# A vision tower with routed experts: loads, ranks, a table load, a bank and the last values in another order

### Which function is being tuned?

```python
h = silu(patches @ W1 + b1) @ W2 + b2
h = h + attention(layernorm(h), q, k, v, o)          # per image, 36 x 36, causal
xf = layernorm(h)
logits = gelu(xf @ gw1 + gb1, approximate=False) @ gw2 + gb2
topk_w, topk_idx = top_k(softmax(logits), 2)
out = mlp(xf, Ws1, bs1, Ws2, bs2)                    # shared expert, gelu by tanh
for e in range(8):
    out = out + gates[:, e:e+1] * mlp(xf, We1[e], be1[e], We2[e], be2[e])
return h + out
```

### Which lines change?

In the load queue the second chunk of patches goes ahead of the second token weights and two rows, and the small constants move from ScalarE's queue to this one. On TensorE, in one step, a transpose goes behind an embedding part; in the last but one attention step the values' projection goes ahead of other work; the last output projection goes ahead of the second logits; each routing step does its ranks first, and the shared hidden layers are split in halves around them. On VectorE slots are made before the next choice and not after it. ScalarE loads the gelu table with a tiny activation after the last exponential. The fourth shared chunk writes bank 6, and the second rows transpose goes ahead of the first up projection.

```diff
+def out_bank(j):
+    return 6 if j == EARLY - 1 else 5 - j % 2
...
             for k in range(KP):
                 load(w1[:, k, :], a["w1"][:, k, :], f"first{k}_in")
+            load_patch(1)
             load(w2, a["w2"], "w2_in")
             load(b2r, a["rows"][:, 0:D].broadcast_to([P, D]), "b2_in")
             load(v_row[:], a["rows"][:, D:2 * D], "vrow_in")
-            load_patch(1)
+            load(const[:, 0:SMALL], a["const"][:, 0:SMALL], "const_in")
             load(wqk, a["wqk"], "wqk_in")
...
                     embed_part(second)
-                    norm1_t(TOKEN_IN[s])
+                    if s > 1:
+                        norm1_t(TOKEN_IN[s])
...
                 embed_part(last)
+                if s == 1:
+                    norm1_t(TOKEN_IN[s])
                 values(s - 1)
...
+                if s == GROUPS - 2:
+                    keys_or_values(s)
                 if s != GROUPS - 3:
                     hidden_ahead(s - LATE, 1)
                 values(s - 1)
                 if s - 1 in PROJECT_IN:
                     norm2_t(PROJECT_IN[s - 1])
-                keys_or_values(s)
+                if s != GROUPS - 2:
+                    keys_or_values(s)
...
             norm2_t(TT - 2)
+            project(TT - 1)
             route_logits(1)
-            project(TT - 1)
...
+                if j == EARLY - 1:
+                    pe.wait_ge(S["be1_ready"], 1)
+                    pe.wait_ge(S["table_steps"], 1)
...
             def route_small(i):
+                rank(i - 4)
                 route_logits(i - 2)
                 logits_t(i - 3)
-                rank(i - 4)
...
-            for i in range(2):
-                shared_hidden(i)
-                route_small(CK + i)
+            for half in range(2):
+                shared_hidden(0, half)
+            route_small(CK)
+            shared_hidden(1, 0)
+            route_small(CK + 1)
+            shared_hidden(1, 1)
+            rank(CK - 2)
+            logits_t(CK - 1)
             shared_out(0)
-            logits_t(CK - 1)
-            rank(CK - 2)
-            shared_hidden(2)
             rank(CK - 1)
...
             for i in range(1, EARLY - 1):
+                for half in range(2):
+                    shared_hidden(i + 1, half)
                 shared_out(i)
-                shared_hidden(i + 2)
+            for half in range(2):
+                shared_hidden(EARLY, half)
...
             rows_t(Group(4, 0, 0, TILES))
             shared_out(EARLY - 1)
+            rows_t(Group(4, 0, 1, TILES))
...
                 act_exp(s)
+                if s == GROUPS - 1:
+                    nc.scalar.activation(warm[:], cols[:, 0:1], ACT.Gelu)
+                if s == GROUPS - 2:
+                    act_keys_or_values(s)
...
-            for i in range(CK + 1):
-                if i >= 2:
-                    slots(i - 2)
-                if i < CK:
-                    choose(i)
+            for i in range(CK):
+                if i >= 1:
+                    slots(i - 1)
+                choose(i)
```

More of the change, by code:

```diff
@@ L872, in logits_t, with shared_hidden @@
                 last.then_inc(S["logitt_done"], 1)
[L874 to L881, removed]
+            def shared_hidden(j, half):
+                if half == 0:
+                    if j == 0:
+                        pe.wait_ge(S["ws1_in"], 16)
+                        pe.wait_ge(S["gelu_done"], CK - 1)
+                    if j == 1:
+                        pe.wait_ge(S["gelu_done"], CK)
+                    wait(pe, S["shgelu_done"], j - 1)
+                at = shared_bank(j)
+                last = hidden(j, ws1, (bank[at], bank[at + 1]), range(2 * half, 2 * half + 2))
+                if half == 1:
+                    last.then_inc(S["sh_done"], 1)
             def rank(j):
@@ L900, in shared_out @@
                     for c in range(CH):
-                        b = 5 - j % 2 if j < CK - 1 else 5 - i
+                        b = out_bank(j) if j < CK - 1 else 5 - i
                         last = mm(bank[b][:, i * D:(i + 1) * D], gh[j % 2][:, c, i * P:(i + 1) * P],
@@ L946, in rows_t @@
                 if G.is_number(1):
-                    pe.wait_ge(S["acc_ready"], EARLY)
+                    pe.wait_ge(S["acc_ready"], EARLY - 2)
                 pe.wait_ge(S[f"xe{u4}_in"], 16 * G.use(4))
@@ L977, in step_d @@
                     up(at(1))
-                if at(0).exists and not at(0).is_number(0):
+                if at(0).exists and not at(0).is_number(0) and not at(0).is_number(1):
                     rows_t(at(0))
@@ L992, in _ @@
                 if i + 1 < CK:
-                    shared_hidden(i + 1)
+                    for half in range(2):
+                        shared_hidden(i + 1, half)
                 shared_out(i)
@@ L1105, in step_a @@
                     act_xn2t(PROJECT_IN[s - 1])
-                act_keys_or_values(s)
+                if s != GROUPS - 2:
+                    act_keys_or_values(s)
             def load(dst, src, s):
@@ L1115, in _ @@
             load(cols[:], a["cols"], "cols_in")
-            load(const[:, 0:SMALL], a["const"][:, 0:SMALL], "const_in")
             act.wait_ge(S["cols_in"], 16)
@@ L1429, in dve_shared @@
                 r = resid[:, j * 2 * D:(j + 1) * 2 * D]
-                V.tensor_tensor(r, bank[5 - j % 2][:, :], r, ALU.add).then_inc(S["acc_ready"], 1)
-            for i in range(CK + 1):
-                if i >= 2:
-                    slots(i - 2)
-                if i < CK:
-                    choose(i)
+                V.tensor_tensor(r, bank[out_bank(j)][:, :], r, ALU.add).then_inc(S["acc_ready"], 1)
+            for i in range(CK):
+                if i >= 1:
+                    slots(i - 1)
+                choose(i)
                 if i == 0:
```

### What did one profiled run look like?

One profiled execution on the slowest core, in us unless ns is written; L12 is line 12 of the kernel. 1 busy time (PEld: TensorE's weight loads), 2 busy tenths in 40 slices (PEclk: granted clock), 3 DMA queues, 4 the chain that ended last, 5 costly groups with the idle time before them and its releaser, 6 DMA issues.

```text
span 498.9 us, 13880 instructions
## 1 busy us (share of the span) xinstructions
PE 483.6 (97%) x4735; PEld 425.0 (85%) x4736; DVE 258.3 (52%) x695; ACT 198.6 (40%) x509; POOL 207.0 (41%) x273
## 2 busy tenths in 40 slices
PE   7999999999999999998899988999999999999997
PEld 4887888888888888887677878999999999999886
DVE  1546775776667677666445681333333333333293
ACT  1133444354335445446644432343343343343221
POOL 1223565656466546545277750322322322322100
PEclk9999999999999999999999999999999999999999
DMA  8932002490000000000843342222222222221493
GB/s 260 278 87 66 1 10 59 123 407 5 1 1 3 1 3 3 2 3 1 340 191 110 110 167 63 64 79 73 64 73 76 64 81 69 64 79 39 131 356 115
DMA packets 36882, 46.45 MB, mean 93 GB/s; under 512 B 11233, under 2 KB 32770, under 8 KB 36450
## 3 DMA queue, kind: packets, MB, share of 16 engines
q1 hardware_dynamic: 31106, 34.37, 21.5%
q0 software_dynamic: 3792, 10.51, 6.1%
q10 hardware_dynamic: 1936, 0.92, 0.7%
HBM read 31.70 MB, written 14.08 MB: 92 GB/s over the span
## 4 chain that ended last, share of the span: by engine, by line
PE 89%; DVE 3%; SPq 2%; DMA 2%; issue 2%; ACT 1%; POOL 0%; DVEq 0%
PE low L960 15%; PE high L971 15%; PE high L613 10%; PE low L718 9%; PE bank L557 6%; PE low L654 6%; PE bank L902 5%; PE high L679 4%; PE low L710 3%; PE bank L587 3%; PE low L668 3%; PE low L696 2%; PE bank L718 2%; PE bank L950 2%; DMA arena<-in_patch 2%
## 5 line engine op out<-in xcount | busy, mean ns | idle before, releaser
L1699 POOL DMA_INDIRECT away<-routed,etok x43 | 48.8, 1134 | 123.0 <-DVE routed L1546 123.0
L960 PEld LDWEIGHTS low<-routed,arena 128*128 128x128 f32 x688 | 83.5, 192 | 2.9 <-issue 0.8
L960 PE MATMUL low<-routed,arena 128*128 128x128 f32 x688 | 83.8, 275 | 0.6 <-ACT routed L1165 0.6
L971 PE MATMUL high<-arena,routed 128*128 x344 | 81.2, 380 | 0.0
L971 PEld LDWEIGHTS high<-arena,routed 128*128 128x128 f32 x344 | 62.1, 190 | 6.7
L1173 ACT ACTIVATE routed<-low,be1c 128x128 f32<-128x128 f32 x172 | 49.0, 368 | 21.1 <-issue 19.3
L1546 DVE TENSOR_TENSOR routed<-high,arena 128x256 f32<-128x256 f32 x43 | 18.3, 425 | 75.2 <-PE high L971 75.2
L613 PE MATMUL high<-x_all,wattn 128*128 128x216 f32 (+1 forms) x264 | 50.9, 343 | 0.0
L1165 ACT COPY routed<-bank 128x256 f32<-128x256 f32 x43 | 16.0, 372 | 77.3 <-PE bank L950 77.3
L613 PEld LDWEIGHTS high<-x_all,wattn 128*128 128x128 f32 x264 | 45.7, 190 | 0.3
L557 PE MATMUL bank<-arena,tokw 128*128 128x256 f32 x168 | 42.6, 382 | 0.0
(11 more groups left out here) (165 smaller groups left out, 783.5 us busy)
## 6 DMA issues: line engine op xcount, KB each, us to landing
routed<-slots SPq DMA_DIRECT2D x43, 132.0 KB, 2.2
we<-in_we SPq DMA_DIRECT2D x1, 4096.0 KB, 16.4
arena<-in_we SPq DMA_DIRECT2D x1, 4096.0 KB, 13.5
we<-away SPq DMA_DIRECT2D x9, 256.0 KB, 5.4
arena<-away SPq DMA_DIRECT2D x9, 256.0 KB, 5.9
out_acc<-resid SPq DMA_DIRECT2D x8, 256.0 KB, 6.4
slots<-pad SPq DMA_DIRECT2D x8, 132.0 KB, 1.8
ws<-in_ws SPq DMA_DIRECT2D x2, 512.0 KB, 6.9
```

The costliest lines, as they stand in the source:

```text
L960: last = mm(bank[2 + G.par][:, c * P:(c + 1) * P], up_w[G.par][:, k, c * P:(c + 1) * P], xe_t[G.par][:, k, :], start=k == 0, stop=k == CD - 1)
L971: last = mm(bank[6 + G.par][:, 0:D], ehid_t[G.par][:, c, :], we2[:, ds(e * (CH * D) + c * D, D)], start=c == 0, stop=c == CH - 1)
L1699: G_.indirect_dma_start(out=away, out_offset=bass.IndirectOffsetOnAxis(ap=etok[G.r][:, 0:1], axis=0), in_=eout[G.r][:, :], in_offset=None) ...
```

### How fast was the old version?

| what | before |
|---|---|
| median of 3 runs | 501.6 us (500.24 to 501.91) |
| profiled execution, its time | 500.74 us |
| its span | 498.9 us |
| TensorE matmul busy | 483.6 us (97%) |
| VectorE, ScalarE, GpSimd busy | 258.3, 198.6, 207.0 us |
| granted TensorE clock | full in all 40 slices |
| DMA over the first 32 us | 7.06 MB; 280 to 380 GB/s in most slices between 4 and 24 us |
| a choice of two tiles on VectorE | 275.38 to 277.33 us |
| the four indirect scatters of a chunk | one every 1.27 us, back to back at 272 us and after |
| totals of the ranks on TensorE | 283.82 us |
| first load of gathered rows issued | 298.05 us |

### What happened to the run time?

Change in run time: -1.4%.

The changed kernel takes 494.34 us (median of 4 runs, 494.27 to 494.43) against 501.71 us (500.24 to 501.91): 7.4 us less, a ratio of 0.9859 with a 95% interval of 0.984 to 0.9878. Its profiled execution took 494.38 us, with a span of 492.5 us.

A forecast was written before the change was run, and what follows sets the result against it. TensorE was taken as the bound, busy 483.6 of 498.9 us, so only idle time could be won. Terms of 3.1 + 2.3 + 0.5 - 0.8 gave 5.1 us, less a little for overlap: 497.0 us, range 495.0 to 499.3.

The forecast's parts named there:

- all 2.3 us go: At the first gathered rows: scatters start some 2.9 us and pads some 3 us sooner, removing the whole 2.3 us wait.
- the second logits wait 1.6 us: Before the second logits: a 0.9 us projection fills part of TensorE's 1.6 us wait, for a gain of 0.8 us.
- placing the second patches ahead of 385 KB of other loads: At the start: patches come about 1.4 us sooner at 330 GB/s, against a TensorE wait of 2.2 us.
- two waits for a choice: In routing, with half a shared chunk between two steps: TensorE waits twice about 0.4 us, minus 0.8 us.
- The rival in which ranks first would stall TensorE by 0.7 us at every step: Routing steps: about 0.7 us lost nine times; with late loads, an end near 503.5 us; chance of slower 0.04.
- The other half of that rival: Load queue: second weights and constants arrive after TensorE wants them; with rank stalls near 503.5 us, chance of slower 0.04.
- The second rows ahead of the first up projection: At the second rows: the free bank takes another 0.5 us off.
- the first-norm transpose: At the transpose that waits 0.7 us: 0.9 us of embedding goes ahead of it, for a gain of 0.5 us.
- The last values sooner: Before the probability transposes: most of a 0.7 us wait goes, less what the next scores then wait, gaining 0.4 us.
- The early table load: On ScalarE: alone it gives nothing, as ScalarE isn't what is waited for there.
- a little off its sum: At the end of the sum of 5.1 us: a little is taken off for gains that overlap, giving 497.0 us.

### What the prediction had right, and the cost that it left out

**The measured outcome and its main cause.** The kernel went from 501.7 us to 494.3 us, mainly because TensorE, which bounds it, sits idle for less time: 15.3 us before (span 498.9 us, busy 483.6 us) and 9.1 us after (492.5 and 483.4 us) in the profiled executions. Between runs whose mean granted clock of TensorE is 1.0, the gain is 5.8 us (a median of 500.18 us in ten runs before, 494.34 us in four after): less idle time and a shorter routing step. The other 1.5 us are the clock. In 26 of 36 runs of the kernel before it fell for a part of the run, and by its time (501.71 us; the runs with one fall took 501.2 to 502.05 us) the median run is one of them; it fell in none of the changed kernel's four runs. That the change as a whole makes the falls rarer is borne out by these counts, and by the kernels with one part of it put back, in which the clock fell in 4 of 14 runs; which of its parts does so is not shown.

**What the forecast lacked: the clock.** It was 497.0 us with a range down to 495.0 us, from a sum of 5.1 us, and the kernel came out at 494.3 us. The step that failed was to price every wait by its own length, as in "all 2.3 us go" or "the second logits wait 1.6 us", with no term for the clock. With the 5.8 us of the full-clock runs the forecast's own start of 501.6 us gives 495.8 us, inside the range; the 1.5 us of the clock take it out. A sign of it was in view: the waits were read in an execution at full clock that took 500.74 us, and the median was 501.6 us. With nothing changed but the place of the last projection, so that TensorE sits idle 1.6 us before the second logits again, the changed kernel took 495.4 to 495.5 us in four runs and 496.9 to 497.05 us in two, in which the mean granted clock was 0.997. In a profiled execution of the kernel before with only the new load order, the clock stood at 0.50 from 239 to 241 us behind that wait, and the stretch to the next logits took 6.92 us and not 5.28 us.

**The patches.** The forecast was 1.4 us for placing the second patches ahead of 385 KB of other loads and moving 122 KB of constants (the two together are 1.5 us at its 330 GB/s). They were worth 1.7 us: with the old load order put back the changed kernel took 496.0 us at full clock. The term was a little small. The second chunk's embedding started at 12.87 to 13.34 us in four traces with the old order and at 11.16 to 11.28 us in four with the new one. The kernel before was profiled in the execution with the latest of these, 13.34 us, so the 2.2 us between its trace and that of the changed kernel are more than the usual gain.

**The gathered rows.** The forecast was that all 2.3 us of the wait for the first gathered rows would go, since scatters and pad writes, nearly tied, would both finish some 3 us sooner. The mechanism was right: the last scatter is issued at 288.2 us (294.3 us before), pads end at 289.0 us (295.9 us), and the wait is gone. Against TensorE's own lead of 4.0 us at the first shared hidden layer, that is 2.2 and 2.9 us sooner. The price was near the forecast too, two waits for a choice of 0.4 us forecast and 0.3 us each measured. With the order of ranks, slots and shared layers alone put back the changed kernel took 496.2 us at full clock, 1.8 us more.

**A term that was absent: the routing step.** Ranks placed first make each of five steps 0.1 us shorter (4.72 us against 4.82 us), 0.4 us together by the lead at both ends. The rival in which ranks first would stall TensorE by 0.7 us at every step did not come: only the two steps with half a shared layer between them wait. The other half of that rival, weights and constants that arrive too late, did not come either: no wait for them is in the trace.

**The smaller terms.** The second rows ahead of the first up projection gave 0.8 us (the lead grows from 5.6 to 6.4 us), not 0.5 us: beside the wait of 0.6 us a gap of about 0.15 us went in which TensorE waited for nothing that the trace shows. This part was not run by itself. The projection ahead of the second logits was forecast at 0.8 us and gave 0.8 us alone in the kernel before, 0.9 us between the traces, and 1.1 us where it was put back in the changed kernel. Behind the first-norm transpose were 0.3 us, not 0.5 us, as half a microsecond of waiting for the values came in its place. The last values sooner gave 0.1 us, not 0.4 us: they took 0.7 us from the probability transposes and gave 0.3 us back before the scores, and the order around them changed. The early table load was forecast to give nothing; it was not run by itself, so its worth stays open.

**The sum again.** At full clock the three parts that were put back one at a time cost the changed kernel 1.7 us (loads), 1.8 us (routing order) and 1.1 us (projection), 4.6 us of the 5.8 us. By the lead between the two traces, with the loads' 1.7 us for its first term, the sum is 1.7 (loads) + 0.3 (transpose) + 0.1 (values) + 0.9 (projection) + 0.4 (steps) + 1.6 (rows: 2.3 less 0.7 for the waits for choices and the splits) + 0.8 (second rows) = 5.8 us. Three small terms of it, 1.2 us together, rest on the traces alone: transpose, values and second rows. The forecast took a little off its sum, 0.5 us, for gains that overlap. They did not: at full clock the loads alone gave the kernel before 1.7 us (498.45 us, one run), the routing order alone 1.9 us (498.33 us), the projection alone 0.8 us (499.36 us), about what each is worth in the changed kernel.

**What stays open.** Where most drops of the clock sit is not known; one was seen in a trace. In the kernel before, with its three waits of over 1.5 us, the clock fell in 26 of 36 runs, and the mean was down to 0.990 in two of them (505.5 us in the slower). With the wait for patches alone taken away it still fell in 9 of 10 runs, with the wait for gathered rows alone taken away in 7 of 10, and with the wait before the second logits cut to 0.5 us in 4 of 12 (11 of 17 in the kernel before beside it, so that this may be chance). The changed kernel with any one of the three put back fell to 0.997 or 0.996 in 4 of 14 runs. Four runs of the changed kernel without a drop do not show that it never has one.

### What carries over to other kernels?

Before a wait is priced, look at how the runs spread: when the times of a kernel stand in steps and the mean granted clock stands in steps with them, its waits can cost more than their length, and the profiled execution may be one of the lucky ones. In this kernel a wait of 1.6 us on the engine that bounds it cost 3.2 us in the one trace in which the clock fell behind it, and one independent projection of 0.9 us moved into it won 1.1 us even without such a fall. Look also at how far the arrival of the first loads differs between executions, 0.5 us here, before the difference between two traces is taken for a gain. Where TensorE waits for a chain that runs on other engines (ranks, slots, scatters, pads), follow that chain back to the first place where TensorE itself feeds it late, and move the small work there ahead of the large; the large work loses nothing by coming 0.4 us later.

### What did the runs show of the hardware that was not expected?

- In one profiled execution a wait of 1.56 us, behind a stretch where TensorE was busy for 1.00 of 2 us, was followed by a granted clock of 0.50 (1.2 GHz) and by 1.64 us of loss. In the profiled executions of three other kernels with the same wait (1.55 or 1.56 us), the kernel before among them, the clock stayed at 1.00 there. Over 36 runs of the kernel before, 26 had a mean clock below 1.0. The page "TensorE: Matmul & The Clock Gate" of the Trainium skill says, in "What's actually happening", that the number of slow matmuls at the start of a kernel varies from run to run; the runs here show such chance in the middle of a kernel.
- The order of small matmuls behind a run of large ones matters by 0.1 us a step: eight matmuls with 8-column weights directly behind a hidden layer start 3.63 us after its first matmul (252.85 to 256.48), ranks with 128-column weights 3.46 us after it (252.51 to 255.97). Of that 0.17 us the rest of the step takes 0.07 us back.
- Loads issued in the same order land at different times in different executions: the second chunk's embedding, which waits for its patches, started at 12.87, 12.89, 13.06 and 13.34 us in four traces with the old load order.
